# Token-MLP coefficients: two batch pairs spread on chip, six through DRAM; expert table built in eight parts

### What is the reference?

```python
signal = byte_ids / 127.5 - 1.0                                   # (16, 1024)
feats = sqrt((signal*cos_p)**2 + (signal*sin_p)**2)               # = |signal| in each of 64 columns
h = layernorm(feats @ W1 + b1) * ln_g + ln_b                      # 128 hidden columns
h = gelu(h) @ W2 + b2
n = layernorm(h);  h = h + softmax(n @ n.T / 8) @ n               # per batch of 1024 tokens
n = layernorm(h).reshape(-1, 64)                                  # 16384 tokens, 256 to a route
f = relu(n @ Wi.T + bi)
for l in range(2):
    f = relu(f @ Ws[l].T + bs[l] + (f @ Wr[l, e].T + br[l, e]) + f)   # e: the expert of the token's route
out = h + f @ Wo.T + bo
```

### What was edited?

The tokens are loaded in four DMAs, so that a partition holds a quarter, a pair and a place within it. For the first two pairs (`EXPANDED = 2`) the coefficients do not go through DRAM: VectorE multiplies `mr_part` by four 0/1 columns for each pair (`rows_x`), and each half batch gets six accumulating products over 32 partitions instead of one. Their weights `w_rows` come from one product with a row of ones and a ScalarE copy. The other six pairs still go through DRAM, half of their loads being issued by GpSimd. `keep_awake` runs get shorter (36, 14 and 10 become 28, 10 and 4). The expert table is made in parts of two experts instead of four: one part ahead of the MLP, one and the shared entry at `u == 8`, four in turn 0 with the routing numbers, two in turn 1. At the end `outer_end(1)` is put ahead of `y_transposes(B2)`, and the four last stores are issued by SyncE and ScalarE, two each.

```diff
-CHUNK = 4
+CHUNK = 2
+EXPANDED = 2
...
+        def load_tokens(eng, quads):
+            by_quad = x.rearrange("(u e) (h j f) -> e h u j f", e=2, h=2, f=P)
+            for quad in quads:
+                eng.dma_start(x_sb[rows(quad), :], by_quad[quad // 2, quad % 2]).then_inc(s_load["x"], 16)
...
             sp.dma_start(b1_sb[:, :], b1).then_inc(s_load["w1"], 16)
+            load_tokens(sp, (0, 1))
...
-            load_rows(sp, (0, 1))
+            load_rows(sp, (0, 1), s_rows)
...
-                for f in range(2):
-                    sp.dma_start(out[B1, (4 * f + 2 * n) * P:(4 * f + 2 * n + 2) * P, :].rearrange("(k p) d -> p k d", p=P),
-                                 by_half(y_out[:, Q1, :])[:, f, 2 * n:2 * n + 2, :]).then_inc(end["store"], 16)
+                store_side(sp, n, 0)
...
-            pool.wait_ge(s_prep, PREP_PARTS)
+            pool.wait_ge(s_prep, PREP_FOLD)
...
+            load_rows(pool, (2, 3), s_rows_pool)
...
-            keep_awake(36, ps_c[:, :])
+            keep_awake(28, ps_c[:, :])
             pe.wait_ge(s_gw, GW_STEPS)
+            pe.wait_ge(s_ones, 2)
+            pe.matmul(ps_o[:, :], ones16[:, :], gw_part[:, :, :, :].rearrange("o n v h -> o (n v h)"), start=True, stop=True)\
+              .then_inc(s_w_rows, 1)
...
-            keep_awake(14, ps_c[:, :])
-            pe.wait_ge(s_gw_rows, 2)
-            pe.wait_ge(s_rows, 16 * QUADS)
+            keep_awake(10, ps_c[:, :])
+            pe.wait_ge(s_w_rows, 2)
...
+            def hidden_expanded(u):
+                wait(pe, s_gelu, 2 * u)
+                pe.wait_ge(s_expand, NG * (u + 1))
+                terms = [(0, 0, v) for v in range(2)] + [(1, 0, v) for v in range(2)] + [(0, 1, v) for v in range(2)]
+                for t, (w_part, x_part, v) in enumerate(terms):
+                    for quad in range(QUADS):
+                        e, f = quad // 2, quad % 2
+                        m = pe.matmul(ps_s[:, e, f * HALF:(f + 1) * HALF], w_rows[rows(quad), w_part, v, :],
+                                      rows_x[rows(quad), u, 2 * x_part + v, :, :].rearrange("p j f -> p (j f)"),
+                                      start=(t == 0), stop=(t == len(terms) - 1))
+                        if t == len(terms) - 1 and f == 1:
+                            m.then_inc(s_hid, 1)
...
             def mlp_step(u):
-                if u < STEPS:
+                if u == 1:
+                    project(1, 0)
+                if u == EXPANDED:
+                    pe.wait_ge(s_gw_rows, 2)
+                    pe.wait_ge(s_rows, 32)
+                    pe.wait_ge(s_rows_pool, 32)
+                if u < EXPANDED:
+                    hidden_expanded(u)
+                elif u < STEPS:
...
             outer_end(0)
+            outer_end(1)
             y_transposes(B2, bank[0])
-            outer_end(1)
...
+            act.wait_ge(s_w_rows, 1)
+            act.activation(w_rows[:, :, :, :].rearrange("p n v h -> p (n v h)"), ps_o[:, :], ACT.Identity).then_inc(s_w_rows, 1)
             act.wait_ge(s_prep, PREP_PARTS)
             store_rows(act, 1)
-            load_rows(act, (2, 3))
...
+            for n in range(2):
+                act.wait_ge(end["out"], n + 1)
+                store_side(act, n, 1)
...
+            for u in range(EXPANDED):
+                for j in range(NG):
+                    dve.tensor_scalar(rows_x[:, u, :, j, :], mr_part[:, :, :, :].rearrange("p n k f -> p (n k) f"),
+                                      place_in_quad[:, NG * u + j:NG * u + j + 1], None, ALU.mult).then_inc(s_expand, 1)
...
-            to_entries(slice(E, E + 1))
             experts_to_table(0)
-            experts_to_table(CHUNK)
...
+                if u == 8:
+                    experts_to_table(CHUNK)
...
                 if u == 8:
                     squares(0, n1, 2, xsq)
+                    shared_to_table()
...
                 if begun:
-                    experts_to_table(2 * CHUNK)
-                    experts_to_table(3 * CHUNK)
+                    route_and_inner()
+                    for n in range(2, 6):
+                        experts_to_table(n * CHUNK)
...
+                if isinstance(i, int) and i == 1:
+                    for n in range(6, E // CHUNK):
+                        experts_to_table(n * CHUNK)
```

More of the change, by code:

```diff
@@ L53 @@
 PREP_VAR = 18
-PREP_PARTS = 25
+PREP_PARTS = 26
 TERMS = 3
@@ L96, in tower @@
         h3_end = at("h3_end", [P, T], F32, 24 * T)
+        rows_x = at("rows_x", [P, EXPANDED, PARTS * 2, NG, P], F16, 8 * T)
+        w_rows = at("w_rows", [P, PARTS, 2, H], F16, 16 * T)
         table32 = sb("table", [P, E + 1, ENTRY])
@@ L107, in tower @@
         ones = sb("ones", [D, P])
+        ones16 = sb("ones16", [1, P], F16)
+        place_in_quad = sb("place_in_quad", [P, EXPANDED * NG])
         w1_sb = sb("w1_sb", [D, H])
@@ L214, in tower @@
         s_rows = sem("s_rows")
+        s_expand = sem("s_expand")
+        s_w_rows = sem("s_w_rows")
+        s_rows_pool = sem("s_rows_pool")
         s_route = sem("s_route")
@@ L304, in store_rows, with load_rows @@
                           mr_part[:, :, :, :].rearrange("p n k f -> p (n k) f")).then_inc(s_scratch, 16)
-        def load_rows(eng, quads):
+        def load_rows(eng, quads, there):
             eng.wait_ge(s_scratch, 32)
@@ L311, in load_rows @@
             for quad in quads:
-                tokens = scratch.rearrange("r (u k t) -> k r u t", k=QUADS, t=HALF)
-                eng.dma_start(mlp_x[quad * P // QUADS:(quad + 1) * P // QUADS:P // QUADS // ROWS, :, :], tokens[quad]).then_inc(s_rows, 16)
+                tokens = scratch.rearrange("r (k u t) -> k r u t", k=QUADS, t=HALF)
+                eng.dma_start(mlp_x[quad * P // QUADS:(quad + 1) * P // QUADS:P // QUADS // ROWS, EXPANDED:, :],
+                              tokens[quad][:, EXPANDED:, :]).then_inc(there, 16)
+        def load_tokens(eng, quads):
+            by_quad = x.rearrange("(u e) (h j f) -> e h u j f", e=2, h=2, f=P)
+            for quad in quads:
+                eng.dma_start(x_sb[rows(quad), :], by_quad[quad // 2, quad % 2]).then_inc(s_load["x"], 16)
         def by_place(part):
@@ L347, in side, with store_side @@
             return by_half(ap)[:, :, 2 * n:2 * n + 2, :]
+        def store_side(eng, n, f):
+            eng.dma_start(out[B1, (4 * f + 2 * n) * P:(4 * f + 2 * n + 2) * P, :].rearrange("(k p) d -> p k d", p=P),
+                          by_half(y_out[:, Q1, :])[:, f, 2 * n:2 * n + 2, :]).then_inc(end["store"], 16)
         def by_parity(ap):
@@ L601, in scores, with project @@
                     m.then_inc(s_score, 1)
-            def mlp_step(u):
-                if u < STEPS:
+            def project(u, e):
+                b = 2 * (u - 1) + e
+                wait(pe, s_gelu, b + 1)
+                wait(pe, s_ht[e], u - 1)
+                for f in range(2):
+                    m = pe.matmul(hid[e][f * D:(f + 1) * D, :], w2_sb[:, :],
+                                  probs[:, b % 4, f * HALF:(f + 1) * HALF], start=True, stop=True)
+                m.then_inc(s_w2, 1)
+            def hidden_expanded(u):
[10 more added lines that the diff above has]
+                            m.then_inc(s_hid, 1)
+            def mlp_step(u):
+                if u == 1:
[7 more added lines that the diff above has]
+                elif u < STEPS:
                     wait(pe, s_gelu, 2 * u)
@@ L614, in mlp_step @@
                 if u == 0:
-                    keep_awake(10, ps_c[:, :])
+                    keep_awake(4, ps_c[:, :])
                 if u >= 2:
@@ L629, in mlp_step @@
                     for e in range(2):
[L630 to L636, removed]
+                        if u > 1 or e == 1:
+                            project(u, e)
             for u in range(STEPS + 1):
@@ L851, in _ @@
         def _(act):
-            act.dma_start(x_sb[:, :], x.rearrange("b (q f) -> (b q) f", f=P)).then_inc(s_load["x"], 16)
             act.dma_start(ln_g_sb[:, :], ln_g).then_inc(s_load["rows"], 16)
+            load_tokens(act, (2, 3))
             act.dma_start(ln_b_sb[:, :], ln_b_col).then_inc(s_load["ln_b"], 16)
@@ L1040, in _ @@
             dve.memset(ones[:, :], 1.0).then_inc(s_ones, 1)
+            dve.memset(ones16[:, :], 1.0).then_inc(s_ones, 1)
             dve.memset(mlp_x[:, :, :], 0.0).then_inc(s_zero, 1)
-            dve.wait_ge(s_load["x"], 16)
+            dve.wait_ge(s_load["x"], 16 * QUADS)
             step(dve.tensor_scalar(tok_a[:, 0, :], x_sb[:, :], 1.0 / 127.5, -1.0, ALU.mult, ALU.add))
@@ L1072, in _ @@
             assert done[0] == PREP_VAR, done[0]
+            dve.wait_ge(s_ident, 4)
+            step(dve.tensor_reduce(place_in_quad[:, :], ident[:, :].rearrange("p (k m) -> p m k", k=QUADS)[:, 0:EXPANDED * NG, :],
+                                   AX.X, ALU.add), chained=False)
             dve.wait_ge(s_root, 1)
@@ L1082, in _ @@
             assert done[0] == PREP_PARTS, done[0]
+            for u in range(EXPANDED):
```

(37 more changed lines are left out.)

### Where does the old version spend its time?

One profiled execution on the slowest core, in us unless ns is written; L12 is line 12 of the kernel. 1 busy time (PEld: TensorE's weight loads), 2 busy tenths in 40 slices (PEclk: granted clock), 3 DMA queues, 4 the chain that ended last, 5 costly groups with the idle time before them and its releaser, 6 DMA issues.

```text
span 342.1 us, 7276 instructions
## 1 busy us (share of the span) xinstructions
PE 332.7 (97%) x2122; PEld 139.0 (41%) x2122; DVE 264.3 (77%) x454; ACT 254.2 (74%) x495; POOL 153.7 (45%) x159
## 2 busy tenths in 40 slices
PE   6989999999999999999999999999999999999995
PEld 2424333333443434443434444434443434343553
DVE  7899958647676888787988798878888896846563
ACT  1268796668787979788787878787878787777772
POOL 4201321173645465647373737383647465613210
PEclk9999999999999999999999999999999999999998
DMA  5400230044343535454545453544454545544303
GB/s 178 146 27 3 45 81 0 2 92 136 89 117 95 122 89 145 103 131 115 131 92 154 92 153 90 145 101 130 90 152 94 152 92 144 124 131 137 86 0 92
DMA packets 76682, 35.02 MB, mean 102 GB/s; under 512 B 65686, under 2 KB 74456, under 8 KB 76536
## 3 DMA queue, kind: packets, MB, share of 16 engines
q1 hardware_dynamic: 74916, 32.13, 37.9%
q0 software_dynamic: 192, 2.25, 1.8%
q10 hardware_dynamic: 1556, 0.43, 0.5%
HBM read 2.74 MB, written 4.46 MB: 21 GB/s over the span
## 4 chain that ended last, share of the span: by engine, by line
PE 88%; DVE 8%; ACT 1%; issue 1%; DMA 0%; SPq 0%; DVEq 0%; ACTq 0%
PE ps_o L649 34%; PE ps_s L599 26%; PE ps_a L677 3%; PE ps_c L712 3%; PE ps_c L657 3%; PE ps_a L695 2%; PE ps_b L698 2%; PE ps_a L698 2%; PE ps_b L695 2%; PE ps_a L696 2%; PE ps_b L696 2%; PE ps_o L634 1%; PE ps_a L634 1%; DVE table L1104 1%; PE ps_s L787 1%
## 5 line engine op out<-in xcount | busy, mean ns | idle before, releaser
L907 ACT ACTIVATE probs<-ps_s 128x1024 f32<-128x1024 f32 x128 | 130.6, 1036 | 10.7 <-PE ps_s L599 8.3
L649 PE MATMUL ps_o<-probs,xn 128*64 128x512 f32 x512 | 118.0, 599 | 0.0
L599 PE MATMUL ps_s<-lo_hi,hi_lo 64*128 64x512 f16 x256 | 76.7, 378 | 0.0
L599 PE MATMUL ps_s<-hi_lo,lo_hi 64*128 64x512 f16 x256 | 75.8, 378 | 0.0
L505 POOL TENSOR_TENSOR lnstat<-lnstat,minus_half 128x8 f32<-128x8 f32 x31 | 60.9, 1964 | 2.4
L649 PEld LDWEIGHTS ps_o<-probs,xn 128*64 128x64 f32 x512 | 33.5, 136 | 66.7 <-issue 60.7
L1214 DVE SCALAR_TENSOR_TENSOR h_lo<-h_hi,h 128x512 f16<-128x512 f16 x56 | 46.1, 822 | 5.8
L511 POOL TENSOR_TENSOR hl<-xn,hl 128x512 f16<-128x512 f32 x16 | 18.6, 1160 | 68.2 <-DVE hl L1190 68.2
L599 PE MATMUL ps_s<-hi_lo 64*128 64x512 f16 x128 | 48.1, 376 | 0.0
L599 PE MATMUL ps_s<-lo_hi 64*128 64x512 f16 x128 | 48.1, 376 | 0.0
L1209 DVE TENSOR_SCALAR h_hi<-h 128x512 f16<-128x512 f32 x56 | 31.1, 555 | 16.4 <-ACT h L930 16.4
(11 more groups left out here) (207 smaller groups left out, 592.9 us busy)
## 6 DMA issues: line engine op xcount, KB each, us to landing
wsel<-table SPq DMA_DIRECT2D x56, 193.0 KB, 2.2
lo_hi<-hi_lo SPq DMA_DIRECT2D x32, 128.0 KB, 2.3
out_h<-y_out SPq DMA_DIRECT2D x15, 256.0 KB, 2.6
stage<-in_experts POOLq DMA_DIRECT2D x1, 2064.0 KB, 8.0
wide<-stage SPq DMA_DIRECT2D x8, 129.0 KB, 2.1
hi_lo<-hl SPq DMA_TRANSPOSE x16, 3.1
out_h<-y_out SPq DMA_DIRECT2D x4, 64.0 KB, 1.9
yn_t<-hl SPq DMA_TRANSPOSE x15, 3.1
```

The costliest lines, as they stand in the source:

```text
L599: m = pe.matmul(ps_s[:, c % 2, f * HALF:(f + 1) * HALF], keys[f][:, c * P:(c + 1) * P], queries[f][:, f * HALF:(f + 1) * HALF], start=(n = ...
L649: m = pe.matmul(ps_o[f * D:(f + 1) * D, :], xn[:, q, c * D:(c + 1) * D], probs[:, c, f * HALF:(f + 1) * HALF], start=(c == 0), stop=(c == ...
L907: act.activation(probs[:, c, :], ps_s[:, c % 2, :], ACT.Exp, scale=float(D) ** -0.5, accum_out=denom[:, q, c:c + 1]).then_inc(s_exp, 1)
```

### How long did it take before?

| what | value |
|---|---|
| median of 3 runs | 344.11 us (343.95 to 344.3) |
| the profiled execution's own time | 344.23 us |
| its span | 342.1 us |
| TensorE busy | 332.7 us (97%) |
| VectorE busy | 264.3 us (77%) |
| ScalarE busy | 254.2 us (74%) |
| GpSimd busy | 153.7 us (45%) |
| chain that ended last | PE 88%, DVE 8%, ACT 1%, issue 1% |
| mean granted TensorE clock | 0.997 |

### What was expected?

TensorE was taken to bound the kernel from the MLP's transposes on; -1.9 (start) + 1.0 (wait in turn 1) - 0.8 (end) = -1.7 us, so 342.4 us, range 341.1 to 343.8.

### Did it help?

Run time stayed within half a per cent, up by 0.38%.

The change made the kernel slower: 345.71 us (344.85 to 346.05, 7 runs) against 344.11 us (343.95 to 344.40, 7 runs). The ratio is 1.0038, with a 95% interval of 1.0024 to 1.0052. The profiled execution took 346.0 us, its span is 343.8 us; the span before was 342.1 us.

The account below looks back on a forecast made before the run.

Parts of the forecast that it names:

- The start, 1.9 us forecast: Ahead of the MLP's transposes: first transposes start near 23.4 us instead of 25.32, 1.9 us earlier.
- Loading the tokens in four pieces: At the start: costs about half a microsecond, so the coefficients are there at 13.2 us instead of about 12.6.
- The wait of about 1 us in turn 1: First context copy: about 6.5 us more VectorE work ahead of it makes TensorE wait about 1 us.
- The strongest way to the other side: Table parts of two experts cost nearly as much as four; context copy some 4 us late, 345.4 us; slower: chance 0.08.
- The end, 0.8 us saved forecast: Last stores: two queues halve SyncE's 1.98 us of issuing; with VectorE delayed a little, 0.8 us is saved.
- The halved issue time: At the end: SyncE needs 1.98 us to issue four stores, and two queues halve that.

### Why was the prediction wrong?

The change was forecast to save 1.7 us, as the sum of a start 1.9 us earlier, a wait of about 1 us on TensorE in turn 1, and 0.8 us saved at the end. It lost 1.6 us. The main cause: the change puts two parts of the expert table (two experts each, made by VectorE) into turn 1, ahead of a context copy (ctx_t, the copy of a batch's attention result that TensorE needs for its transposes). They make VectorE late for that copy and SyncE late for a later transpose; TensorE waits 1.05 and 0.57 us, and this takes back more than the early start gave. With just these two parts moved to a stretch of the MLP where VectorE idled, the kernel took 343.43 us instead of 345.54, and less than the kernel before (344.2 beside them).

The spans, cut at three events of the traces (differences of start times, in us):

| stretch | before | changed | parts moved out of turn 1 | order at the end put back | both | tokens in one load |
|---|---|---|---|---|---|---|
| to the MLP's first transposes | 25.32 | 23.75 | 23.93 | 22.89 | 23.62 | 22.69 |
| from there to the context copy of batch 14 | 279.69 | 282.07 | 280.21 | 282.03 | 280.24 | 281.89 |
| from there to the result of batch 13 | 26.89 | 27.28 | 27.16 | 27.35 | 27.14 | 27.06 |
| from there to the end | 10.20 | 10.70 | 10.70 | 9.93 | 9.90 | 10.66 |
| span | 342.1 | 343.8 | 342.0 | 342.2 | 340.9 | 342.3 |

The context copy of batch 14, in the timelines of the kernel before, of the changed one, and with the parts moved:

```profile
305.01 0.69 DVE L1261 COPY ctx_t<-ps_o 128x512 f32<-128x512 f32 x1 [1.72 <-PE ps_o L649]
```

```profile
305.82 0.69 DVE L1328 COPY ctx_t<-ps_o 128x512 f32<-128x512 f32 x1 [1.58 <-PE ps_o L698]
```

```profile
304.14 0.69 DVE L1331 COPY ctx_t<-ps_o 128x512 f32<-128x512 f32 x1 [1.69 <-PE ps_o L698]
```

Against the forecast the start is 0.3 us worse, the middle stretch 1.4 (2.38 longer, 1.0 forecast), the third 0.4, the end 1.3 (0.5 longer, 0.8 saved forecast). So two terms failed, the wait in turn 1 first, the end second.

- **The start, 1.9 us forecast: right in kind and nearly in size.** The profiles of the kernels with four token loads show 1.4 to 2.4 us, 1.57 in the one beside the timed runs. Loading the tokens in four pieces was put at half a microsecond; VectorE used them 1.67 to 2.11 us later than before (4.71 to 5.15 us, not 3.04), and the coefficients that it computes from them came 1.1 to 1.98 us later. Not all of that counted, because TensorE's shortened identity products ended nearly as late: it stood waiting for VectorE's spread rows for 0.90 us in the timed profile, for 0.89 and 0.15 in two others, and not at all in two. With the tokens in one early load again, the kernel took 345.11 us, some tenths less, which is not clear of noise.
- **The wait of about 1 us in turn 1: the step that failed.** It counted the work ahead of the first context copy only, and stopped there. TensorE waits 0.28 us for that copy. The two parts that the change makes in turn 1 were in no term of the sum: VectorE is with them until 77.57 us, and the next context copy starts at 78.88, where with the parts moved away VectorE is ready for it 3.24 us ahead. That TensorE's wait there, 1.05 us, is the size forecast for the first copy is chance. The same lateness reaches TensorE a second time, through SyncE, which issues in order: it waits for the whole table before it selects weights, and the transpose for batch 3 stands behind the selection. The middle stretch is 2.38 us longer than before, 0.52 with the parts moved: these two parts cost 1.86 us.
- **Part of that lateness comes from GpSimd, by an estimate.** The two parts took 6.11 us in turn 1 and 4.40 in turn 0, because two of their operations ran beside GpSimd's and took three times as long. TensorE wanted the copy at 78.57 us (79.62 less the wait) and it was done at 79.57; without those 1.7 us it would have been done near 77.9, in time. No run separates the two: where the parts were moved to, they met neither the deadline nor GpSimd.
- **The strongest way to the other side named a mechanism that did not happen.** It was that parts of two experts cost nearly as much as parts of four and make the first context copy 4 us late, with 345.4 us. A part of two took 2.20 us in turn 0 (53.33 to 55.53), a part of four 3.81 before (53.33 to 57.14, from one add to the next), and the first context copy came 0.68 us earlier than before. That the time is near the one named is luck.
- **The end, 0.8 us saved forecast: 0.5 lost.** The halved issue time was taken for a gain, and the transposes of batch 14, which the change puts last, for a small delay of VectorE. From the result of batch 13 to the end the changed kernel takes 10.70 us, the kernel before 10.20. With the order put back and the stores still on two queues it is 9.9: the two queues save 0.3 us, and the new order costs 0.8. What it moves late is a 256 KB store, which then runs beside the four last ones; a 64 KB store took 2.7 to 2.8 us to land there, 2.2 to 2.5 with the order put back.
- The third stretch is 0.2 to 0.5 us longer in every variant than before. In all with four token loads TensorE waits 0.2 to 0.4 us in the last turns for a transposing DMA (yn_t), which it does not in the kernel before, nor with the tokens in one load, where the stretch is the least longer (0.17). What brings the wait about was not tried.

### What carries over to other kernels?

When work is moved out of a crowded start, look for the next deadline of the engine that takes it on, in every turn that it lands in, and not only at the first one; and follow the queues that wait for that work: here SyncE's, which issues in order, handed the lateness on to the transpose behind it. Look too at what the other engines run at the new place. Idle time that the change itself opens is the first place to put such work: here 3.86 us stood idle on VectorE one step after the start. At the end of a kernel, look at when the last and largest stores begin, and not only at the last arithmetic: here the last addition ended 7.1 us after the result of batch 13 with the new order and 7.0 with the old one, but the kernel 3.6 us after that addition and 2.9.

### What did the runs show of the hardware?

An operation of VectorE took three times as long beside one of GpSimd. In turn 1 the same two operations that took 0.43 and 0.42 us in turn 0 took 1.27 and 1.26. GpSimd in that stretch of the changed kernel (timeline of POOL):

```profile
71.62 1.55 POOL L531 TENSOR_TENSOR hl<-yn,hl 128x512 f16<-128x512 f32 x1 [1.26 <-DVE hl L1264]
...
75.92 1.37 POOL L544 TENSOR_TENSOR h_all<-h_all,mean 128x512 f32<-128x512 f32 x1
```

Each of the long ones began under one of these (72.19 and 76.31) and ended 0.29 and 0.28 us after it (spans of GpSimd are rough in these profiles); GpSimd's first was itself longer than before the change (1.16 us), having begun under an operation of VectorE. So 6.11 us went into the two parts of turn 1, and 4.40 into two parts in turn 0. The Trainium skill, SBUF — State Buffer, section "SBUF: two separate sides", says that the two engines share a pair of ports as "an **exclusive lock**, not a bandwidth split": of a GpSimd operation and a VectorE operation in a two-port mode or with two inputs in SBUF, the one that starts first holds the pair for its whole instruction. The trace fits this, with ends that follow each other as told; it does not show the ports themselves, nor the mode of an operation.

Executions of the changed kernel also start at different paces. TensorE's 28 identity products took 7.96 us in one profile, 8.30 in another of the same kernel and 9.01 in that of the kernel with the parts moved out of turn 1. In each the first of them start 0.43 us apart and the later ones 0.21; this is where the pace changes in the first of these profiles (their weight loads, timeline of PEld):

```profile
7.60 0.15 PEld L585 LDWEIGHTS ps_c<-ident 128*128 128x128 f16 x1 [0.28 <-issue]
7.90 3.77 PEld L585 LDWEIGHTS ps_c<-ident 128*128 128x128 f16 x18 [0.16 <-issue]
```

In the kernel with the parts moved it changes near 10.1 us. A product has 512 columns, so by an estimate from these rows the paces are those of 1.2 and of 2.4 GHz (512 in 0.43 and in 0.21 us), but the profile's granted clock is 1.00 on both sides of the change. The first hidden product starts when these products are through or when VectorE's spread rows are there, whichever is later (15.02 to 16.05 us in the five profiles with four token loads, 14.82 with one), and in all six the first transposes come 7.87 or 7.88 us behind it. The spread of the times stayed with the tokens in one load (344.48 to 346.16 us). What sets the moment at which the pace changes is open.
